# A Macaron block on one core: the attention's Gram product from rounded rows and remainders

### Which function is being tuned?

```python
def _L0_attn_ref(x, Wqkv_w, Wqkv_b, gn_w, gn_b, out_w, out_b):
    qkv = x @ Wqkv_w.T + Wqkv_b
    qkv = qkv.reshape(B, S, 3, H, Dh)
    q, k, v = (qkv[:, :, 0], qkv[:, :, 1], qkv[:, :, 2])
    a = jnp.einsum('bthd,bshd->bhts', q, k)
    ctx = jnp.einsum('bhts,bshd->bthd', a, v)
    g = ctx.transpose(0, 2, 3, 1)
    mean = g.mean(axis=(2, 3), keepdims=True)
    var = ((g - mean) ** 2).mean(axis=(2, 3), keepdims=True)
    gh = (g - mean) * jax.lax.rsqrt(var + EPS)
    gh = gh * gn_w.reshape(H, Dh, 1) + gn_b.reshape(H, Dh, 1)
    ctx = gh.transpose(0, 3, 1, 2).reshape(B, S, Dm)
    return ctx @ out_w.T + out_b
...
x = x + 0.5 * _L0_ffn_ref(_layernorm(x, axis=-1), ...)
x = x + _L0_attn_ref(_layernorm(x, axis=-1), ...)
x = x + 0.5 * _L0_ffn_ref(_layernorm(x, axis=-1), ...)
```

### What was edited?

Before the Gram product, ScalarE rounds each half of XA (behind units 8 and 9) and GpSimd takes the remainders (units 9 and 11); both stand side by side in XH. Behind unit 12 TensorE multiplies the rounded rows by [rounded, remainder], 256 columns at once, which gives H and the cross term L. VectorE forms H + L for one factor, and the transposed cross term enters through a second small product (HL with WkT, then Q with WvT). The column sum comes from two reductions of VectorE (XS) and two one-column products. The second half of the next step's normalisation moves from unit 10 to 11, and some buffers move into W_in, which is free by then. Declarations are left out below.

```diff
-                sp.wait_ge(xa_ready, b + 1)
+                sp.wait_ge(xa_half, 2 * (b + 1))
                 sp.dma_start(xa_rows[b].rearrange("(j p) d -> p j d", p=P),
-                             XA[:, :, 0:P]).then_inc(xa_stored, 16)
+                             XA[:, :, :]).then_inc(xa_stored, 16)
...
+                    if attention and u in (9, 11):
+                        h = (u - 9) // 2
+
+                        pool.wait_ge(xa_high, 2 * (p - ATT0) + h + 1)
+                        half_tiles = slice(h * TILES, (h + 1) * TILES)
+                        pool.tensor_tensor(XH[:, half_tiles, 1, :], XA[:, half_tiles, :],
+                                           XH[:, half_tiles, 0, :].bitcast(F32), ALU.subtract).then_inc(xa_low, 1)
...
-                if u == 11:
-
-                    pe.wait_ge(xa_ready, b + 1)
+                if u == 12:
+
+                    pe.wait_ge(xa_summed, 2 * (b + 1))
+                    for h in range(2):
+                        pe.matmul(attP[:, 2 * P:2 * P + 1], XS[:, h, :], ones[:, 0:1], start=(h == 0), stop=(h == 1))
+                    pe.wait_ge(xa_low, 2 * (b + 1))
                     for j in range(BT):
-                        mm = pe.matmul(attP[:, 0:P + 1], XA[:, j, 0:P], XA[:, j, :],
+                        mm = pe.matmul(attP[:, 0:2 * P], XH[:, j, 0, :], XH[:, j, :, :].rearrange("p h d -> p (h d)"),
                                        start=(j == 0), stop=(j == BT - 1))
                     mm.then_inc(att_pe, 1)
                 if u == 14:
 
-                    pe.wait_ge(att_act, ATT_ACT * b + 3)
-                    pe.matmul(attP[:, 0:P], GS[:, 0:P], WvT[:, :], start=True, stop=True)
+                    pe.wait_ge(att_act, ATT_ACT * b + 2)
+                    pe.wait_ge(gram_seq, 2 * (b + 1))
+                    pe.matmul(attP[:, 0:P], GS[:, :], WvT[:, :], start=True, stop=True)
                     pe.matmul(attP[:, P:2 * P], s_row[:, :], WvT[:, :], start=True, stop=True)
+                    pe.matmul(attP[:, 3 * P:4 * P], HL[:, 0:P], WkT[:, :], start=True, stop=True)
                     pe.matmul(attP[:, 2 * P:3 * P], s_row[:, :], ident[:, :],
                               start=True, stop=True).then_inc(att_pe, 1)
                 if u == 17:
                     pe.wait_ge(att_seq, v + 10)
-                    pe.matmul(attP[:, 0:P], WkT[:, :], P1[:, :], start=True, stop=True).then_inc(att_pe, 1)
+                    pe.wait_ge(att_act, ATT_ACT * b + 3)
+                    pe.matmul(attP[:, 0:P], WkT[:, :], P1[:, :], start=True, stop=False)
+                    pe.matmul(attP[:, 0:P], Q[:, :], WvT[:, :], start=False, stop=True).then_inc(att_pe, 1)
...
-                    if u == 9:
-                        ins.then_inc(xa_ready, 1)
-                if u == 12:
+                        if j % TILES == TILES - 1:
+                            ins.then_inc(xa_half, 1)
+                if u == 9:
+                    act.wait_ge(xa_half, 2 * (b + 1))
+                    act.copy(XH[:, TILES:BT, 0, :], XA[:, TILES:BT, :]).then_inc(xa_high, 1)
+                if u == 8:
+                    act.wait_ge(xa_half, 2 * b + 1)
+                    act.copy(XH[:, 0:TILES, 0, :], XA[:, 0:TILES, :]).then_inc(xa_high, 1)
+                if u == 13:
                     act.wait_ge(att_pe, ATT_PE * b + 1)
-                    act.copy(GS[:, :], attP[:, 0:P + 1]).then_inc(att_act, 1)
-                if u == 13:
+                    act.copy(HL[:, :], attP[:, P:2 * P + 1]).then_inc(att_act, 1)
 
                     act.wait_ge(att_act, ATT_ACT * b + 1)
                     act.activation(s_row[:, :], ones[:, :], ACT.Identity,
-                                   scale=GS[:, P:P + 1]).then_inc(att_act, 1)
-                    act.activation(Gn[:, :], attP[:, 0:P], ACT.Identity,
-                                   scale=1.0 / SEQ).then_inc(att_act, 1)
+                                   scale=HL[:, P:P + 1]).then_inc(att_act, 1)
+                if u == 16:
+                    act.wait_ge(att_seq, ATT_OPS * b + 10)
+                    act.copy(Q[:, :], attP[:, 3 * P:4 * P]).then_inc(att_act, 1)
...
-                    if w in ((15, 16) if early else (10 if attention and s == 0 else 9,)) and not last:
-                        for part in (w - 15,) if early else (0, 1):
+                    if w in ((15, 16) if early else (10, 11) if attention and s == 0 else (9,)) and not last:
+                        for part in (w - 15,) if early else (w - 10,) if attention and s == 0 else (0, 1):
                             normalise(t0 + s + 2, 2 * ((p + 1) % BATCH) + s, part)
...
+                if u in (8, 10):
+                    h = (u - 8) // 2
+                    dve.wait_ge(xa_half, 2 * b + h + 1)
+                    dve.tensor_reduce(XS[:, h, :], XA[:, h * TILES:(h + 1) * TILES, :].rearrange("p j d -> p d j"),
+                                      AX.X, ALU.add).then_inc(xa_summed, 1)
                 if u == 13:
                     dve.wait_ge(att_act, ATT_ACT * b + 1)
-                    dve.tensor_scalar(Gc[:, P:P + 1], GS[:, P:P + 1], 1.0 / SEQ, None,
+                    dve.tensor_tensor(GS[:, :], attP[:, 0:P], HL[:, 0:P], ALU.add).then_inc(gram_seq, 1)
+                    dve.scalar_tensor_tensor(Gn[:, :], HL[:, 0:P], 2.0, attP[:, 0:P], ALU.mult,
+                                             ALU.add).then_inc(gram_seq, 1)
+                    dve.tensor_scalar(Gc[:, P:P + 1], HL[:, P:P + 1], 1.0 / SEQ, None,
                                       ALU.mult).then_inc(att_seq, 1)
-                    dve.tensor_scalar(nmu[:, :], GS[:, P:P + 1], -1.0 / SEQ / SEQ, None,
+                    dve.tensor_scalar(nmu[:, :], HL[:, P:P + 1], -1.0 / SEQ, None,
                                       ALU.mult).then_inc(att_seq, 1)
                 if u == 15:
 
                     dve.wait_ge(att_pe, ATT_PE * b + 2)
                     dve.wait_ge(att_seq, v + 8)
-                    dve.scalar_tensor_tensor(P1[:, :], bvb[:, :], GS[:, P:P + 1], attP[:, 0:P],
+                    dve.wait_ge(gram_seq, 2 * (b + 1))
+                    dve.scalar_tensor_tensor(P1[:, :], bvb[:, :], HL[:, P:P + 1], attP[:, 0:P],
...
-                    dve.tensor_tensor(quad[:, :], attP[:, 0:P], AT[:, 0:P], ALU.mult).then_inc(att_seq, 1)
+                    dve.scalar_tensor_tensor(quad[:, :], attP[:, 0:P], 1.0 / SEQ, AT[:, 0:P], ALU.mult,
+                                             ALU.mult).then_inc(att_seq, 1)
```

More of the change, by code:

```diff
@@ L169, in macaron_kernel @@
         ashift = sb("ashift", [P, BT])
-        XA = sb("XA", [P, BT, P + 1])
+        XH = sb("XH", [P, BT, 2, P], F32R)
         lgT = sb("lgT", [P, P])
-        GS = sb("GS", [P, P + 1])
-        s_row = sb("s_row", [P, P])
         nmu = sb("nmu", [P, 1])
@@ L195, in macaron_kernel @@
         XAB = W_in[:, 0:3, :, :].rearrange("p u i d -> p (u i d)")[:, 0:BT * P]
+        XA = W_in[:, 6:9, :, :].rearrange("p u i d -> p (u i) d")[:, 0:BT, :]
+        spare = W_in[:, 9:12, :, :].rearrange("p u i d -> p (u i d)")
+        XS = spare[:, 0:2 * P].rearrange("p (h d) -> p h d", h=2)
+        GS, Q, s_row, HL = (spare[:, 2 * P:3 * P], spare[:, 3 * P:4 * P], spare[:, 4 * P:5 * P],
+                            spare[:, 5 * P:6 * P + 1])
         XAT = W_in[:, 3:6, :, :].rearrange("p u i d -> p (u i) d")[:, 0:BT, :]
@@ L245, in macaron_kernel @@
         att_act = sem("att_act")
-        xa_ready = sem("xa_ready")
+        xa_half, xa_high, xa_low = sem("xa_half"), sem("xa_high"), sem("xa_low")
+        xa_summed, gram_seq = sem("xa_summed"), sem("gram_seq")
         xa_stored, xa_in, xat_ready = sem("xa_stored"), sem("xa_in"), sem("xat_ready")
@@ L504, in pair @@
                                            RT4[:, :, :, 0].bitcast(F32), ALU.subtract).then_inc(router_split, 1)
-                    if first and u == 24:
-                        pool.memset(XA[:, :, :], 1.0)
                     if w == (14 if early else 3) and not last:
```

### What did one profiled run look like?

The page is one execution under the profiler, slowest core; times in us unless marked ns, Lnnn a source line. Parts: engine busy times, 40 slices in busy tenths (PEclk is TensorE's granted clock), DMA queues, the critical chain, the costliest instruction groups (busy, mean ns, idle before and its releaser), DMA issues.

```text
span 638.6 us, 9958 instructions
## 1 busy us (share of the span) xinstructions
PE 632.5 (99%) x2905; PEld 524.7 (82%) x2905; DVE 520.0 (81%) x1572; ACT 394.4 (62%) x784; POOL 463.9 (73%) x401
## 2 busy tenths in 40 slices
PE   8999999999999999999999999999999999999997
PEld 7787888888888888888888888888888888888886
DVE  6898878787977879778797797977988878787674
ACT  4866656556575665756667556675565656565553
POOL 6997876777677677776767767686677777767664
PEclk9999999999999999999999999999999999999999
DMA  8726372543638335383353733637436362450710
GB/s 234 263 84 246 86 265 51 166 136 78 236 86 230 115 98 202 83 230 119 89 210 83 223 123 73 246 84 196 159 76 252 66 246 71 150 181 21 279 33 34
DMA packets 128343, 94.26 MB, mean 148 GB/s; under 512 B 84113, under 2 KB 110625, under 8 KB 128289
## 3 DMA queue, kind: packets, MB, share of 16 engines
q1 hardware_dynamic: 128288, 93.63, 47.1%
HBM read 81.55 MB, written 12.06 MB: 147 GB/s over the span
## 4 chain that ended last, share of the span: by engine, by line
PE 93%; POOL 5%; ACT 1%; issue 0%; DVE 0%; DVEq 0%; POOLq 0%
PE gateP L559 10%; PE gateP L563 10%; PE gateP L560 10%; PE yP L563 10%; PE yP L560 10%; PE yP L559 10%; PE upP L559 10%; PE upP L560 10%; PE upP L563 10%; POOL A_lo L431 3%; POOL W_lo L424 2%; PE attP L644 1%; PE yP L693 1%; PE backP L678 1%; PE attP L678 1%; PE backP L629 1%
## 5 line engine op out<-in xcount | busy, mean ns | idle before, releaser
L431 POOL TENSOR_TENSOR A_lo<-A,A_hi 128x512 fp32r<-128x512 f32 x287 | 369.7, 1297 | 121.3 <-ACT A_hi L933 120.8
L959 ACT ACTIVATE gateP<-gateP 128x512 f32<-128x512 f32 x252 | 146.5, 581 | 187.2 <-PE gateP L563 186.6
L1398 DVE TENSOR_TENSOR T<-gateP,CB 128x512 f32<-128x512 f32 x252 | 173.5, 689 | 88.7 <-ACT gateP L959 86.1
L933 ACT CAST A_hi<-A 128x512 fp32r<-128x512 f32 x287 | 175.9, 613 | 11.9 <-DVE A L1459 11.1
L1459 DVE TENSOR_TENSOR A<-upP,T 128x512 f32<-128x512 f32 x254 | 173.4, 683 | 3.0
L559 PE MATMUL gateP<-XT_hi,W_hi 128*128 128x512 f32 x288 | 115.5, 401 | 0.0
L559 PE MATMUL yP<-A_hi,W_hi 128*128 128x512 f32 x288 | 112.5, 391 | 0.0
L563 PE MATMUL gateP<-XT_lo,W_hi 128*128 128x512 f32 x288 | 112.3, 390 | 0.0
L563 PE MATMUL yP<-A_lo,W_hi 128*128 128x512 f32 x288 | 112.2, 390 | 0.0
L560 PE MATMUL gateP<-XT_hi,W_lo 128*128 128x512 f32 x288 | 112.2, 390 | 0.0
L560 PE MATMUL yP<-A_hi,W_lo 128*128 128x512 f32 x288 | 112.1, 389 | 0.0
(11 more groups left out here) (244 smaller groups left out, 623.3 us busy)
## 6 DMA issues: line engine op xcount, KB each, us to landing
CB<-combT SPq DMA_DIRECT2D x126, 512.0 KB, 7.1
y_rows<-YB SPq DMA_DIRECT2D x60, 64.0 KB, 1.9
YP<-y_rows SPq DMA_DIRECT2D x15, 256.0 KB, 2.7
x_rows<-XN SPq DMA_DIRECT2D x13, 256.0 KB, 2.3
XB<-x_rows SPq DMA_DIRECT2D x52, 64.0 KB, 2.3
xa_rows<-XA SPq DMA_DIRECT2D x4, 512.0 KB, 4.1
W_in<-xa_rows SPq DMA_DIRECT2D x16, 128.0 KB, 2.9
out_dram<-X SPq DMA_DIRECT2D x7, 256.0 KB, 8.3
```

Source lines behind the costliest of these rows:

```text
L431: pool.tensor_tensor(A_lo[:, slot, :], A[:, slot, :], A_hi[:, slot, :].bitcast(F32), ALU.subtract).then_inc(low_done, 1)
L933: act.copy(A_hi[:, v % SLOTS, :], A[:, v % SLOTS, :]).then_inc(high_done, 1)
L959: act.activation(dst, gateP[u % 2][:, :], ACT.Silu).then_inc(silu_done, 1)
L1398: dve.tensor_tensor(T[:, u % TS, :], silu, weights, ALU.mult).then_inc(gate_weighted, 1)
```

### How fast was the old version?

| | before |
|---|---|
| median of 3 runs | 640.37 us (639.58 to 640.39) |
| the profiled execution | 640.34 us, span 638.6 us |
| granted TensorE clock | 1.0 throughout |
| busy: PE, PEld, DVE | 632.5, 524.7, 520.0 us |
| busy: ACT, POOL | 394.4, 463.9 us |
| chain that ended last | PE 93%, POOL 5%, ACT 1% |

### What was predicted before the run?

TensorE was taken to bound the kernel. Per batch 0.25 us gained and 0.8 lost made 0.55 us slower, 2.2 us in four batches: 642.6 us, between 639.0 and 645.6, with chance 0.6 for slower.

### What happened to the run time?

Slower: a run takes 0.55% more time than it did.

| | before | after |
|---|---|---|
| median of 5 runs | 639.93 us (639.58 to 640.39) | 643.45 us (643.25 to 643.9) |
| span of the profiled execution | 638.6 us | 641.9 us |
| PE, DVE busy | 632.5, 520.0 us | 634.9, 528.3 us |
| ACT, POOL busy | 394.4, 463.9 us | 399.7, 472.6 us |

The ratio is 1.0055 with a 95% interval of 1.0043 to 1.0066: 3.5 us slower. The forecast was 642.6 us. In the runs further down, one launch in seven of the kernel without the two products of the cross term took 2267.06 us and is left out of its ratio; no other launch lies apart from the rest of its kernel.

A forecast was written before the change was run, and what follows sets the result against it.

The forecast's parts named there:

- TensorE bounds the kernel and others matter only when late: Whole kernel: TensorE's products follow one another nearly without a gap; other engines matter only when their result reaches it late.
- the copies make A of unit 10 late by 1.2 us, and unit 12's up products wait, some 0.8 us in a batch: ScalarE's two rounding copies push silu back 1.2 us, and A with it; unit 12's up products stall some 0.8 us per batch.
- the long Gram product, where it stood before, covers this lateness: After unit 11 the long Gram product covered A's lateness; now it comes a unit later, so unit 12 waits.
- VectorE's reductions and GpSimd's subtractions fill what slack is left: In the tightest stretch, GpSimd's two subtractions and VectorE's two reductions fill what slack is left; no separate size given.
- the products of TensorE gain 0.25 us in a batch: Gram product 1.0 us less per batch; added cross-term and one-column products leave 0.25 us gained, 1 us in all.
- The other side: The stretch has more slack than read, no stall appears, products' 1 us gain remains: 638.7 us; chance of faster 0.18.

### Why the prediction came out

The main cause of the 3.5 us is one pair: ScalarE's two rounding copies of XA, 0.60 and 0.62 us each, behind units 8 and 9, together with the Gram product's move from behind unit 11 to behind unit 12. Neither costs much without the other. With the copies in the kernel before (and the split of the next normalisation) and the Gram product left behind unit 11, the time was 640.07 us against 639.55, with an interval that reaches no change; with all of the new kernel's products in the new place but no preparation by the other engines, 640.13 against 639.87; with the copies, the split of the normalisation and the f32 Gram product moved, and nothing else of the change, 643.32 against 639.55.

- That TensorE bounds the kernel and others matter only when late: this held. In the second batch TensorE lost 0.94 us by the starts of its products, all of it where it had waited for VectorE's T and A of units 9 and 10.
- That the copies make A of unit 10 late by 1.2 us, and unit 12's up products wait, some 0.8 us in a batch: this held in the main. A of unit 10 was 1.17 us late, and unit 12's up product started 0.80 us late, but only 0.51 us of it arose at that product. The rest arose at the gate and up products of unit 11 and the gate product of unit 12, which the forecast did not name, and with a longer group behind the last wait the loss is 0.94 us. Without the copies the changed kernel took 640.95 us instead of 643.45.
- That the long Gram product, where it stood before, covers this lateness: this held. ScalarE and VectorE have 1.70 us more for unit 10 when TensorE is at work on the Gram product between units 11 and 12. Moving the f32 product behind unit 12, with the copies in the kernel before, took the time from 640.07 to 643.32 us.
- That VectorE's reductions and GpSimd's subtractions fill what slack is left: they cost nothing beside the copies. Without the reductions the changed kernel took 643.47 us, the same as 643.45. Only with the copies gone do the two kinds together cost 0.8 us (640.95 against 640.13). So the delays of two engines that feed one product did not add here; the later one counted.
- That the products of TensorE gain 0.25 us in a batch: this term was mis-sized. The f32 Gram product was put at 1.95 us from its busy time, but from its first start to that of the product behind it, it took 1.70 us (267.17 to 268.87 us in the trace of the kernel before). The new one took 1.04 us (270.90 to 271.94), not 0.95, the one-column products 0.36 us (270.54 to 270.90) and not the 0.3 that was estimated from no row, and the two cross products 0.38 us in a batch, as the changed kernel without them took 641.95 us. That is 0.66 gained and 0.74 spent: 0.08 us lost in a batch where 0.25 gained was forecast. Over four batches this is 1.3 us. The new kernel's products without any preparation by the other engines, 0.3 us over before with an interval that reaches no change, say the same.
- The other side, that the stretch had more slack than read and the time would be 638.7 us, did not come: there were four new waits in the batch.

The size came out better than its terms. By them the two misses add 1.3 us (products) and 0.6 us (0.94 lost and not 0.8) to the forecast of 2.2, some 4.1 us. From batch to batch the traces show 0.97 us, 3.9 us in four. The medians stand only 3.5 us apart. In the profiled executions (spans 3.3 us apart) the rest is made up before the first batch, which the one after reached some 0.5 us earlier; nothing in the forecast foresaw that, and its cause stays open. And 642.6 us was counted from a time before of 640.37 us, which is 639.93 us with two more launches. That a forecast of 2.2 us slower ends 0.85 us from the measured time is in part luck.

The Trainium skill's page Perfetto Trace Analysis, section Identifying the Most-Contended Engine, says that TensorE's matmul busy share is no good measure of how near a kernel is to its limit, as its instructions are pipelined. The case agrees that the share says little: it stayed at 99% in both kernels while 3.5 us were lost. The Trainium skill's page has pipelined instructions look smaller in the trace; here they looked larger, as the f32 Gram product was 1.95 us busy and 1.70 us from its start to the next product's.

### What carries over to other kernels?

A long product that stands between two steps of a double-buffered pipeline also gives the other engines time to catch up; before it is moved or shortened, look which late result it covers. Extra work of those engines is cheap only while the long product still stands ahead of the product that needs their result. Price products by the distance of their starts and not by the busy time of their group, and count delays of engines in one chain by the latest, taking away first the one that ends last.

### What did the runs show of the hardware?

- A reduction by VectorE of 128x512 f32 to 128x128, reading across tiles 512 bytes apart, took 1.09 us, where VectorE's elementwise product of two 128x512 operands took 0.68 us. The Trainium skill's page SBUF — State Buffer, section Door 1: The DMA port swizzle, speaks of lines of 16 bytes, with a penalty for an access that goes to a new line. That fits the 1.09 us, but no run here reads the same numbers side by side.
- Eight products of rounded operands with 256 columns took 1.04 us, 0.13 us each, more than half of the 0.23 us of one with 512 columns.
- A group of three whose first product had to wait costs a little beyond the wait: behind the up product of 269.04, which had waited, the next group started after 0.80 us instead of 0.68. The same shows behind the f32 Gram product, with no such wait: the gate group took 0.78 us (268.87 to 269.65 in the kernel before). In both cases the weights of the first product were loaded no more than 0.03 us ahead of it (268.84 for the gate product of 268.87), against 0.23 us for the up product of 269.65 (269.42). That this is what costs the time is my reading; no run took it apart.
